# Window attention: one exponential over two score banks instead of one for each bank

**Trace summary.** How to read it: one execution, slowest core, us unless ns; L and a number is a source line. 1 busy time by engine, 2 the same in 40 slices (tenths; PEclk the granted TensorE clock), 3 DMA queues, 4 the chain that set the end, 5 groups by cost and what they waited for, 6 DMA issues and landing times. The chain is left out here.

```text
span 6919.5 us, 135021 instructions
## 1 busy us (share of the span) xinstructions
PE 6341.9 (92%) x28576; PEld 2721.1 (39%) x28576; DVE 4782.4 (69%) x11449; ACT 3899.8 (56%) x8459; POOL 3590.7 (52%) x6286
## 2 busy tenths in 40 slices
PE   0799999997999998996999998988999989979988
PEld 0433333444333333444333333443333334434443
DVE  5688887444888885445888883447888864457776
ACT  6677777125577774225777773246777762245555
POOL 4766665113766663116666660127666641146666
PEclk9999999999999999998999999998999999988889
DMA  7222211111222111111222111112222111111111
GB/s 208 43 45 45 47 45 36 54 55 41 47 45 46 46 45 42 53 48 45 46 45 46 45 45 46 54 49 40 45 45 46 45 43 49 54 44 43 43 43 34
DMA packets 700791, 343.89 MB, mean 50 GB/s; under 512 B 360624, under 2 KB 659056, under 8 KB 700528
## 3 DMA queue, kind: packets, MB, share of 16 engines
q1 hardware_dynamic: 700528, 341.09, 20.8%
HBM read 120.54 MB, written 83.89 MB: 30 GB/s over the span
## 5 line engine op out<-in xcount | busy, mean ns | idle before, releaser
L923 DVE TENSOR_REDUCE mx<-ps 128x1 f32<-128x512 f32 x4096 | 2677.1, 685 | 559.5 <-PE ps L536 521.0
L765 ACT ACTIVATE work<-ps 128x512 f32<-128x512 f32 x4096 | 2262.1, 599 | 805.0 <-PE ps L544 804.9
L536 PE MATMUL ps<-work 96*128 96x512 f16 x4096 | 1575.8, 386 | 45.9 <-DVE mx L923 20.9
L544 PE MATMUL ps<-work 98*128 98x512 f16 x4096 | 1563.4, 383 | 12.3 <-ACT work L765 8.2
L1194 POOL TENSOR_TENSOR cv_acc<-cv_acc,cv_tmp 128x256 f32<-128x256 f32 x1792 | 1303.9, 728 | 0.0
L1189 POOL TENSOR_SCALAR cv_tmp<-vT,cw 128x256 f32<-128x256 f32 x2048 | 984.8, 484 | 320.4 <-POOL cv_acc L1194 320.4
L555 PE MATMUL ps<-work,vaug 128*32 128x512 f32 x8192 | 1091.0, 605 | 3.8 <-ACT work L765 3.8
L813 ACT ACTIVATE work<-ps,cols 128x512 f32<-128x512 f32 x512 | 352.0, 688 | 1267.4 <-PE ps L620 1267.4
L1133 POOL TENSOR_TENSOR lnr<-mv,konst 128x4 f32<-128x4 f32 (+1 forms) x320 | 64.4, 201 | 1787.2 <-DVE mv L894 1756.9
L544 PEld LDWEIGHTS ps<-work 98*128 98x128 f16 x4096 | 397.0, 98 | 1200.3 <-ACT work L765 689.9
L536 PEld LDWEIGHTS ps<-work 96*128 96x128 f16 x4096 | 401.2, 98 | 634.7 <-DVE mx L923 384.3
(11 more groups left out here) (122 smaller groups left out, 7791.7 us busy)
## 6 DMA issues: line engine op xcount, KB each, us to landing
work<-parts SPq DMA_DIRECT2D x4096, 32.0 KB, 2.0
work<-xn_scratch SPq DMA_DIRECT2D x256, 128.0 KB, 2.6
work<-conv_scratch SPq DMA_DIRECT2D x256, 128.0 KB, 2.7
work<-in_x SPq DMA_DIRECT2D x32, 512.0 KB, 5.4
xn_scratch<-work SPq DMA_DIRECT2D x32, 512.0 KB, 4.2
conv_scratch<-cv_out SPq DMA_DIRECT2D x256, 64.0 KB, 2.6
conv_scratch<-cv_out SPq DMA_DIRECT2D x128, 128.0 KB, 1.7
work<-in_x SPq DMA_DIRECT2D x128, 128.0 KB, 2.7
```

The source lines that it names most:

```text
L536: pe.matmul(SM[k % 2], qcat[0:MAXROW, t.M.q, j, P * i:P * i + P], kcat[0:MAXROW, t.M.q, j, :], start=True, stop=True).then_inc(s_sm, 1)
L544: pe.matmul(ST[u % 2], kcat[0:MAXROW + 2, t.T.q, j, P * i:P * i + P], qcat[0:MAXROW + 2, t.T.q, j, :], start=True, stop=True).then_inc(s_s ...
L765: act.activation(probs[:, u % 8, :], ST[u % 2], ACT.Exp).then_inc(s_exp, 1)
L923: dve.tensor_reduce(mx[:, t.M.q % 2, k:k + 1], SM[k % 2], AX.X, ALU.max, negate=True) \
```

**Old kernel.**

- time, median of 3 runs: 6923.36 us (6914.87 to 6929.48)
- span of the profiled execution: 6919.5 us
- PE (TensorE) busy: 6341.9 us, 92%
- DVE (VectorE) busy: 4782.4 us, 69%
- ACT (ScalarE) busy: 3899.8 us, 56%
- POOL (GpSimd) busy: 3590.7 us, 52%
- 900 to 1000 us (attention): PE, DVE, ACT busy: 99.32, 85.97, 72.13 us
- transposed scores (line 544): 4096 matmuls, 1563.4 us
- scores for the maxima (line 536): 4096 matmuls, 1575.8 us
- exponentials (line 765): 4096 instructions, 2262.1 us

**Computes.**

```python
# x: (4, 64, 128, 128); two branches of striped windows of 512 tokens (128x4 and 4x128), 4 heads of 16
h = t @ w_embed
img = _ln(h, g1, b1)
qkv = (img @ w_qkv)...                      # q, k, v of 128 channels, 64 for each branch
attn = softmax(einsum('whnd,whmd->whnm', qw, kw), axis=-1)     # 512 x 512 for each window and head
o = einsum('whnm,whmd->whnd', attn, vw) + lepe                 # lepe: 3x3 depthwise convolution of v
h = h + concatenate([x1, x2]) @ w_proj + b_proj
h = h + gelu(_ln(h, g2, b2) @ w_fc1 + b_fc1) @ w_fc2 + b_fc2
y = h @ w_out
# x = x + y, then a mixture of 8 experts, top 2, on every row
```

**Modification.** A score pair, tiles u and u + 1, is issued back to back by TensorE at the even tiles; before, each score product was followed by a product for the maxima. ScalarE waits for both, and one instruction of 1,024 columns over both banks writes two places of `probs`. The semaphore of the exponentials counts pairs, and both products of a pair wait for the exponential of the pair before.

```diff
@@ -207,7 +207,7 @@
 
         ps = ctx.enter_context(nc.psum_tensor("ps", [P, 8, 512], F32))
         bank = [ps[:, i, :] for i in range(8)]
-        SM, ST, O, X0, X1, X2 = bank[0:2], bank[2:4], bank[4], bank[5], bank[6], bank[7]
+        SM, ST, STW, O, X0, X1, X2 = bank[0:2], bank[2:4], ps[:, 2:4, :], bank[4], bank[5], bank[6], bank[7]
         EA, TB = bank[0:4], bank[4:6]
         CH, CT1, CT2, CF, CM, CY = bank[0], bank[1], bank[2], bank[3:5], bank[5], bank[6]
         DT, DL, DB, DY = bank[0:2], bank[2][:, 0:E * G8], bank[3], [ps[:, 4:6, :], ps[:, 6:8, :]]
@@ -250,8 +250,8 @@
         c_hs, c_gl, c_m = sem("c_h_stored"), sem("c_gelu"), sem("c_mlp_in")
         d_nm, d_xt, d_gte, d_e2 = sem("d_normed"), sem("d_xT"), sem("d_gT"), sem("d_exp")
         d_sc = sem("d_experts_scaled")
-        ACT_OWNS = {1: [s_vte, s_vke, s_mxe, s_oev, d_xt, d_gte, d_e2],
-                    2: [s_exp, n_nm, a_ev, c_gl, d_nm],
+        ACT_OWNS = {1: [s_exp, s_vte, s_vke, s_mxe, s_oev, d_xt, d_gte, d_e2],
+                    2: [n_nm, a_ev, c_gl, d_nm],
                     4: [a_nm],
                     3: [d_sc]}
 
@@ -540,7 +540,8 @@
                     i, j = u // NH, u % NH
                     if u == 0:
                         pe.wait_ge(s_mrow, DMA * (t.nT + 2))
-                    pe.wait_ge(s_exp, U * t.nT + u + 1)
+                    if u % 2 == 0:
+                        pe.wait_ge(s_exp, U // 2 * t.nT + u // 2 + 1)
                     pe.matmul(ST[u % 2], kcat[0:MAXROW + 2, t.T.q, j, P * i:P * i + P],
                           qcat[0:MAXROW + 2, t.T.q, j, :],
                               start=True, stop=True).then_inc(s_st, 1)
@@ -550,7 +551,7 @@
                     if g == 0:
                         pe.wait_ge(s_vke, n + 2)
                         pe.wait_ge(s_oev, n + 1)
-                    pe.wait_ge(s_exp, U * n + NH * g + NH + 2)
+                    pe.wait_ge(s_exp, U // 2 * n + NH // 2 * g + NH // 2 + 1)
                     for j in range(NH):
                         mm = pe.matmul(O[32 * j:32 * j + 32, :], vaug[:, win.q, 2 * (g % 2) + g // 2, j, :],
                                        probs[:, (NH * g + j) % 8, :], start=(g == 0), stop=(g == KC - 1),
@@ -564,8 +565,9 @@
                         pe.matmul(X0, wqk[:, t.P.branch, :], qk_view(t.P), start=True, stop=True) \
                             .then_inc(s_qk, 1)
                     for k in range(U):
-                        if t.T:
+                        if t.T and k % 2 == 0:
                             scores(t, k)
+                            scores(t, k + 1)
                         if t.M:
                             scores_for_max(t, k)
                         if k == 1 and t.R:
@@ -761,8 +763,8 @@
                 def exponentials(t, u):
                     if u % NH == 0:
                         act.wait_ge(s_pv, KC * t.nT + u // NH + 15)
-                    act.wait_ge(s_st, U * t.nT + u + 65)
-                    act.activation(probs[:, u % 8, :], ST[u % 2], ACT.Exp).then_inc(s_exp, 1)
+                    act.wait_ge(s_st, U * t.nT + u + 66)
+                    act.activation(probs[:, u % 8:u % 8 + 2, :], STW, ACT.Exp).then_inc(s_exp, 1)
 
                 def slot(t):
                     if t.P:
@@ -771,7 +773,7 @@
                             act.wait_ge(s_cat[h][(t.P.q + 2) % CATQ], DMA * CAT_DMAS * t.P.fills(2) + DMA)
                         act.copy(parts[:, t.P.q % 2, 0, :], X0).then_inc(s_hb, 1)
                     for u in range(U):
-                        if t.T:
+                        if t.T and u % 2 == 0:
                             exponentials(t, u)
                         if u == 1 and t.R:
                             act.wait_ge(s_mxt, t.nR + 3)
```

**Forecast.** TensorE was taken as the bound of the attention stage. 0.55 us in each of 248 windows (136 us) plus 21 us in the 8 windows without row maxima gave +157 us: 7080 us, range 7000 to 7150 us.

**Effect.** Change in run time: +3.6%.

The changed kernel takes 7170.84 us (median; 7169.15 to 7173.28) against 6926.21 us before (median; 6914.87 to 6929.48): ratio 1.0359, 95% interval 1.0344 to 1.0373, so 3.6% slower. The prediction was 7080 us with a range of 7000 to 7150 us: the direction came true, the size did not.

What follows compares the result with a forecast made beforehand.

Steps and rivals of the forecast that it cites:

- the round trip of the wide exponential: Attention stage, from score pair to score pair: at least 0.22 + 0.48 + 1.04 = 1.74 us.
- tiles 10 to 12: TensorE's own work there, 1.49 us, is too short to hide the new cycle: adds 0.25 us a window.
- tiles 2 to 4: Tiles 2 and 3 lose about 0.1 us, since the copy of the output stands ahead of their exponential.
- the move of the score products: Attention stage: no matmul is taken away, VectorE has idle time; no cost was listed for the new order.
- tiles 14 to 0: Not named in the prediction; no loss was listed there.
- tiles 6 to 8: TensorE's own work there, 1.54 us, is too short to hide the new cycle: adds 0.20 us a window.
- The last windows: The 8 windows without row maxima: four pairs each go from 1.08 to 1.74 us, 21 us in all.
- The path to the other side: Shorter ScalarE queue removes TensorE's waits of roughly 0.3 us a window: 77 us less, 6846 us; chance of faster 0.05.

**Why the prediction was right in direction and 90 us short.**

The main cause of the 245 us is two costs of about equal size: TensorE waiting for VectorE, which the new order of the products delays (134 us with that order alone), and the round trip of the wide exponential (108 to 120 us on top of an order in pairs). The prediction did not see the first. Below, a tile is one score product of a window's 16, and "tiles 10 to 12" is the time from the score product of tile 10 to that of tile 12. The distances named are means over the first 61 windows of each image.

1. **The unseen one: the order of the products delays VectorE, and TensorE waits for it.** Where the scores of two tiles are issued back to back, the first product for the maxima comes 0.22 us later, behind both. VectorE reduces tile after tile; in three of the eight pairs of a window (those that start at tiles 0, 8 and 12) it has other instructions between the two reductions, and there it has little or no slack to give. The second product for the maxima, for which it must have finished, then stands still on TensorE, and everything behind it in program order with it. The reordering alone, with narrow exponentials as before, cost 134 us (7057.76 us), and 127 us (117 us by the ratios of the two kernels to the one before) where eight of the nine terms (taps) of the convolution on GpSimd were left out so that VectorE's instructions kept their shortest times (6996.47 against 6869.46 us). In that pair of kernels TensorE's distance grew by 0.08 us at tiles 2 to 4 and by 0.18 and 0.17 us at tiles 10 to 12 and 14 to 0. The prediction priced the move of the score products at nothing, because VectorE had idle time. That was the step that failed: VectorE was busy 86% of the stage, yet by the trace before TensorE's products for the maxima of tiles 11 and 15 already started 0.06 and 0.11 us (median) after the end of the reduction they needed, and within 0.12 us of it in 97 to 98% of the windows. The slack was elsewhere in the window. What the prediction missed by this is 0.19 us at tiles 10 to 12 and 0.225 us at tiles 14 to 0, over 248 windows 103 us, against the 91 us by which 7170.84 us lies above 7080 us; smaller differences go mostly the other way.

2. **The seen one: the round trip of the wide exponential.** The prediction put it at 1.74 us from pair to pair, from the round trip of a narrow exponential and the price of a column. It is 1.72 us, in the last two windows of an image, which have no maxima to make, and at tiles 6 to 8, where 0.20 us more than before was forecast and 0.19 us was measured. The exponential itself takes 1.025 us, forecast 1.04 us. Moving the even product for the maxima ahead of the scores, with the wide exponential kept, freed TensorE of VectorE at tiles 11 and 15: 7043.52 us, 120 us above before. Of its 0.50 us a window 0.39 us is this cost, at tiles 6 to 8 and 10 to 12. On top of the new order the wide exponential added 108 us (7104.27 against 6996.47 us, both without the taps), and 113 us with them (7170.84 against 7057.76 us). The pairing is what keeps this cost small: with the wide exponential and the old order of the products the kernel took 7243.37 us, 320 us above before, as the round trip is then 1.94 us.

3. **Tiles 10 to 12 were bound by something else than thought.** The prediction gave them 0.25 us, set by the exponential. They lost 0.44 us: reduction 9 on VectorE came last, and TensorE stood 0.43 us before the product of tile 11 in one window's timeline. Of this 0.22 us came from the later start of reduction 8 (0.86 us after the score product of tile 8, 0.64 us before), and 0.21 us from the copy between the two reductions, which took 0.82 us on average instead of 0.61 us.

4. **Tiles 14 to 0 were given nothing and lost 0.225 us,** by the same mechanism: the product of tile 15 for the maxima starts 0.06 us after the end of reduction 13, ahead of which VectorE has a multiplication of 0.68 us, and 0.17 us later than before. The score product of tile 0 starts 0.35 us after the exponential it needs. Tiles 2 to 4 were given 0.1 us for the copy of the output on ScalarE and lost 0.07 us, but because of reduction 1: the product of tile 3 for the maxima starts 0.06 us after its end (0.22 us before the change). That was a near hit in size with a wrong reason, so luck.

5. **The last windows.** 21 us was forecast for the eight windows without maxima, 12.4 us was measured. The forecast took four pairs of a window from 1.08 to 1.74 us. One of the four took 1.27 us already, and the other pairs, with a value product, fall: mostly from 1.81 to 1.72 us, the first of the first such window from 2.54 to 2.11 us.

6. **The path to the other side, fewer waits because ScalarE's queue is shorter, did not open.** The prediction put these waits at 0.3 us a window. In the profile before, the idle time of TensorE that an exponential ended was 8.2 us before scores and 3.8 us before value products, 0.05 us a window; and in the windows with maxima the score products of tiles 2 to 15 started 0.35 us or more (median at each tile) after the end of the exponential they needed. ScalarE did become less busy by 125 us, but that was not what TensorE waited for. Two narrow exponentials back to back took 1.09 us from start to end against 1.02 us for a wide one, so even a waiting TensorE has only 0.07 us to win by the merged instruction, and loses the overlap of one bank's scores with the other's exponential.

7. **GpSimd's part.** VectorE's copy is stretched by running GpSimd instructions. With the taps of the convolution left out, which takes the stretch away, the kernel before is 58 us faster (6869.46 us) and the kernel after 67 us (7104.27 us). It shaped the loss at tiles 10 to 12, but about 10 us of the 245 us by the medians, 23 us by the ratios, is all that it adds: where the copy is free, tiles 10 to 12 take 1.72 us after, bound by the exponential, and 1.32 us before.

What stays open: with the even product for the maxima moved ahead, the first reduction of a window waited for TensorE's transpose of the maxima in about one window of four, and why only there was not followed up. The costs are not additive either: at tiles 10 to 12 the wait for VectorE and that for the exponential hide each other, and the order in pairs costs 134 us with narrow exponentials but gains 72 us with wide ones (7170.84 against 7243.37 us). The split into two equal parts holds for adding the order first.

**What to carry to other kernels.**

When the issue order on a saturated engine is changed, list for every consumer when it now gets its first item, not only the one that the change is about: here a product that slipped 0.22 us behind another was paid for where its consumer has extra work between two items. An average busy share doesn't show it; the distance between the end of what an instruction waits for and its start, position by position in the period, does. Merging two consumer instructions over a double buffer saves the fixed cost of one (here 0.17 us of ScalarE's time a pair), but makes the two buffers one. Here that cost time wherever the producer's other work between pairs (1.50 and 1.53 us) was shorter than the whole round trip (1.72 us).

**What the runs showed of the hardware.**

VectorE's copy of 128x512 float32 from SBUF to SBUF took 0.427 us in kernels without the taps, 0.61 us on average in the kernel before and 0.82 us in the one after. In these two kernels it started, in 240 of 256 windows, while GpSimd ran its addition of 0.73 us (0.40 us and 0.17 us after that one's start, median) and ended 0.28 us after the addition's end, although it had started at different points of it. Where it started 0.07 us before the end of a GpSimd instruction, with the wide exponential and the old order of the products, it took 0.427 us.

This is what the Trainium skill says under "SBUF: two separate sides" on its page "SBUF — State Buffer": the port pair that VectorE and GpSimd share is an exclusive lock held for a whole instruction, and the one that comes second blocks fully. The trace agrees, with the 0.28 us above. The operation with two SBUF inputs on `mx`, which the same rule covers, took 0.18 us on average before and 0.545 us on average with the new order and narrow exponentials, and 0.17 us again in that kernel without the taps.

An exponential over two PSUM banks, 128x1024, took 1.025 us against 0.599 us for one bank: 0.83 ns for each column more. ScalarE's copies of 256 and 512 columns from one bank took 0.379 and 0.586 us, 0.81 ns for each column more, so there is no sign of a price for crossing the bank.
